# Two-layer decoder: another order of work in its relative cross-attention, and its loads in one DMA queue

## The chip, the core and the metric

The kernel runs on one NeuronCore of one Trainium2 chip. The core has TensorE (PE: matrix products and transposes into PSUM), VectorE (DVE), ScalarE (ACT), GpSimd (POOL) and SyncE (SP), which here only issues transfers, and 16 DMA engines that serve every queue. The metric is the device time of one execution in microseconds; less is better.

## The reference

Two decoder layers over `x` (16 batch elements, 112 rows, 256 wide) with a context of 375 rows. Each layer has self-attention, cross-attention and a feed-forward part, each followed by a residual sum and a layer norm. Only the second layer's cross-attention matters here: 16 heads of 64, over three pieces of the context (77 text, 16 image, 282 audio rows) with a softmax each. The text piece has relative positions, clipped at 16, in keys and values:

```python
sim = jnp.einsum('bihd,bjhd->bhij', q, k) * SCALE
dist = jnp.clip(jnp.arange(TEXT)[None, :] - jnp.arange(nq)[:, None], -MAXREL, MAXREL) + MAXREL
k2 = rel_k[dist]
sim = sim + jnp.einsum('bihd,ijd->bhij', q, k2) * SCALE
attn = jax.nn.softmax(sim, axis=-1)
out = jnp.einsum('bhij,bjhd->bihd', attn, v)
out = out + jnp.einsum('bhij,ijd->bihd', attn, rel_v[dist])
...
out = out + stream(Wk_ip, Wv_ip, ctx_i) * (jnp.tanh(alpha) + 1.0)
out = out + stream(Wk_ap, Wv_ap, ctx_a) * (jnp.tanh(beta) + 1.0)
out = out.reshape(b, nq, INNER)
return out @ Wo + bo
```

## The kernel before

The program is six stages, one after the other, with a barrier between them. The fifth, `cross_attention_relative` (tiles named `l1xa_`), lies between about 1438 and 2020 us of the profile. Keys and values of all batch elements were projected long before and lie in scratch memory in HBM.

Work is cut into quads: four heads of one batch element `b`, four quads to an element, 64 in all, numbered `n`. Every engine runs one loop over `n` in an order that is written out by hand; they are coupled by semaphores. Quad `n` goes through these steps:

- TensorE: scores of the quad's two pairs of heads (L2160) into four PSUM banks of their own.
- VectorE: `row_max` (L2342 to L2349) adds the relative scores `skew` to the text columns and takes row maxima; ScalarE: `exponentials` (L2283) with sums; VectorE: `invert` (L2357); GpSimd: `normalise` (L2430), twelve multiplications per quad.
- SyncE: `turn_band` stores the text probabilities to scratch (L2090), waits for it, and reads them back skewed (L2094), so that they are sorted by distance. VectorE's `sum_low` (L2369, L2373) sums what lies beyond the clip.
- Three quads later TensorE transposes the probabilities (`turn_probs`, L2170), VectorE copies each of the four out of PSUM (`take_turned`, L2364); four quads later TensorE multiplies by the values (`weigh_values`, L2188) and ScalarE copies the result (`take_out`, L2293).

Once per element there is more: a transpose of `x` (L2124), the query projection in two calls (`project_q`, L2135; `take_q` on ScalarE, L2258), the relative scores of the keys (`relative_keys`, L2147; copied by ScalarE's `take_rel`, L2267; stored and read back skewed by SyncE's `turn_rel`, L2081 and L2085), the output projection (`project_out`, L2197), and on VectorE `add_residual` with the statistics (L2380, L133, L135), on GpSimd the reciprocal root of the variance (`norm.gpsimd`, L145, L147, after `normalise` of the element's first quad), and on VectorE `norm.apply` (L139), which waits for that root.

All of TensorE's small results (x, query, relative keys, transposes, output) go through three PSUM banks `ps_r`. The list `uses` gives their order; use `i` takes bank `i % 3` and waits until use `i - 3` has been copied out:

```python
i = place[u]
if i >= BANKS:
    wait_taken(pe, uses[i - BANKS])
return ps_r[i % BANKS]
```

The keys (`load_k`, four transfers of 375 KB per element) and values (`load_v`, six transfers, 1.5 MB) are issued by ScalarE, in its own queue; everything else by SyncE.

## Time and profile before

| | |
|---|---|
| median of 3 runs | 2193.06 us (2190.76 to 2203.31) |
| profiled execution | 2172.25 us, span 2170.4 us |
| busy over the span | PE 1856.5, DVE 1346.0, ACT 1031.0, POOL 790.1 us |
| mean granted clock of TensorE | 0.937 |
| HBM traffic | 94.42 MB read, 76.28 MB written |

Busy time is what instructions occupied on an engine; TensorE's ends are modelled. Shares over the whole span mix six stages, so the stage is read by stretches and by the timeline.

### The profile page before, as it was taken

The numbers are of one execution on the slowest core, as the hardware profiler recorded it, in microseconds if no ns is written. First come the engines' busy times: TensorE is split into PE (matmuls) and PEld (weight loads), VectorE is DVE, ScalarE is ACT, GpSimd is POOL, SyncE is SP. The second block draws the span as 40 slices with busy tenths as digits, with TensorE's granted clock in tenths as the row PEclk, the third lists the DMA queues.
The fourth block names the chain that finished last, engine by engine and source line by source line (L and its number), as shares of the span: only waits on it lengthen the run. The fifth ranks groups of instructions, "written<-read, shape, count | busy, mean of one in ns | idle before, by whom it ended". The sixth has DMA issues, their size and how long they took to land. (4 is left out here: it accounts for less than half of the span.)

```text
span 2170.4 us, 47757 instructions
## 1 busy us (share of the span) xinstructions
PE 1856.5 (86%) x15940; PEld 1443.0 (66%) x15940; DVE 1346.0 (62%) x5243; ACT 1031.0 (48%) x3514; POOL 790.1 (36%) x1329
## 2 busy tenths in 40 slices
PE   4999999999647888888588799967888898888698
PEld 3676766767424555555588699955667676766587
DVE  2888888888523444543577566636776767777422
ACT  1555555555302333333433366637666666665143
POOL 2444444444301111110011233317666667667122
PEclk9999999999768999997799899988999999999899
DMA  8522323232223222220000000035666667665200
GB/s 256 180 91 99 120 94 124 85 106 100 77 70 92 55 60 65 56 51 8 1 2 1 1 2 2 2 84 134 160 156 152 153 148 171 147 157 126 82 16 18
DMA packets 215848, 190.21 MB, mean 88 GB/s; under 512 B 148360, under 2 KB 190228, under 8 KB 215604
## 3 DMA queue, kind: packets, MB, share of 16 engines
q1 hardware_dynamic: 199028, 138.00, 22.9%
q10 hardware_dynamic: 16576, 49.16, 8.6%
q8 instruction: 128, 2.10, 0.4%
q14 instruction: 116, 0.95, 0.1%
HBM read 94.42 MB, written 76.28 MB: 79 GB/s over the span
## 5 line engine op out<-in xcount | busy, mean ns | idle before, releaser
L2430 POOL TENSOR_SCALAR l1xa_probs<-l1xa_probs,l1xa_inverse,l1xa_gain 112x282 f32<-112x282 f32 (+2 forms) x768 | 341.0, 463 | 197.8 <-DVE l1xa_inverse L2357 197.8
L1559 DVE TENSOR_REDUCE l0xa_neg_max<-l0xa_ps_r 112x2 f32<-112x750 f32 x128 | 114.3, 936 | 174.4 <-PE l0xa_ps_r L1390 174.3
L2283 ACT ACTIVATE l1xa_probs<-l1xa_ps_s,l1xa_neg_max 112x282 f32<-112x282 f32 (+1 forms) x512 | 192.7, 389 | 0.0
L1053 DVE MATCH_REPLACE8 l0sa_left<-l0sa_top,l0sa_left 112x112 f32<-112x112 f32 x768 | 190.6, 260 | 0.3 <-issue 0.2
L2364 DVE COPY l1xa_probsT<-l1xa_ps_r 128x448 f32<-128x448 f32 x256 | 145.3, 609 | 18.4 <-PE l1xa_ps_r L2170 17.6
L2170 PE MATMUL l1xa_ps_r<-all_ident,l1xa_probs 112*96 112x112 f32 (+2 forms) x1024 | 133.1, 277 | 25.9 <-issue 13.5
L1051 DVE MAX8 l0sa_top<-l0sa_left 112x8 f32<-112x112 f32 x768 | 153.2, 262 | 0.0
L1102 POOL TENSOR_SCALAR l0sa_taken<-l0sa_left 112x448 f32<-112x448 f32 x64 | 85.3, 1333 | 178.7 <-DVE l0sa_left L1053 148.5
L2160 PE MATMUL l1xa_ps_s<-l1xa_kT,l1xa_q 64*112 64x375 f32 x512 | 108.4, 521 | 48.6 <-ACT l1xa_probs L2283 48.6
L2283 ACT ACTIVATE l1xa_probs<-l1xa_text,l1xa_neg_max 112x77 f32<-112x77 f32 x256 | 93.7, 366 | 108.6 <-DVE l1xa_neg_max L2349 108.6
L890 PE MATMUL l0sa_ps_c<-l0sa_audio,ctxp_w_k_audio 128*128 128x282 f32 x512 | 141.5, 407 | 2.0 <-ACT l0sa_values L1009 2.0
L2170 PEld LDWEIGHTS l1xa_ps_r<-all_ident,l1xa_probs 112*96 112x96 f32 (+2 forms) x1024 | 107.8, 157 | 47.7 <-DVE l1xa_probsT L2364 19.2
L898 PE MATMUL l0sa_ps_c<-ctxp_w_v_audio,l0sa_audio 128*126 128x512 f32 (+1 forms) x288 | 136.9, 599 | 0.0
L1390 PE MATMUL l0xa_ps_r<-l0xa_k_strip,l0xa_q_strip 16*112 16x375 f32 x512 | 70.1, 620 | 73.2 <-DMA l0xa_q_strip<-l0xa_qT 61.7
L1517 ACT ACTIVATE l0xa_probsT<-l0xa_ps_r 125x672 f32<-125x672 f32 x128 | 86.5, 728 | 70.3 <-PE l0xa_ps_r L1405 70.2
L2188 PEld LDWEIGHTS l1xa_ps_o<-l1xa_probsT,l1xa_v 96*64 96x64 f32 (+2 forms) x2048 | 101.0, 138 | 25.3 <-issue 17.2
L2188 PE MATMUL l1xa_ps_o<-l1xa_probsT,l1xa_v 96*64 96x112 f32 (+2 forms) x2048 | 115.0, 265 | 3.1 <-DVE l1xa_probsT L2364 1.7
L1009 ACT COPY l0sa_values<-l0sa_ps_c 126x512 f32<-126x512 f32 (+4 forms) x100 | 58.4, 584 | 111.4 <-PE l0sa_ps_c L898 100.5
L2283 ACT ACTIVATION_READ_ACCUMULATOR l1xa_probs<-l1xa_ps_s,l1xa_neg_max 112x1 f32 x512 | 108.5, 212 | 0.0
L2346 DVE TENSOR_REDUCE l1xa_neg_max<-l1xa_ps_s 112x2 f32<-112x564 f32 (+1 forms) x256 | 106.6, 458 | 0.1
L890 PEld LDWEIGHTS l0sa_ps_c<-l0sa_audio,ctxp_w_k_audio 128*128 128x128 f32 x512 | 90.7, 190 | 19.3 <-ACT l0sa_values L1009 2.9
L2160 PEld LDWEIGHTS l1xa_ps_s<-l1xa_kT,l1xa_q 64*112 64x112 f32 x512 | 38.6, 175 | 90.2 <-ACT l1xa_probs L2283 51.5
(259 smaller groups left out, 4377.8 us busy)
## 6 DMA issues: line engine op xcount, KB each, us to landing
scratch_k<-l0sa_keys SPq DMA_DIRECT2D x32, 750.0 KB, 4.1
l1xa_kT<-scratch_k ACTq DMA_DIRECT2D x64, 375.0 KB, 4.8
scratch_v_audio<-l0sa_values SPq DMA_DIRECT2D x32, 504.0 KB
scratch_rel<-l1xa_rel SPq DMA_DIRECT2D x32, 444.5 KB, 4.2
l1xa_v<-scratch_v_audio ACTq DMA_DIRECT2D x32, 384.0 KB
l1xa_skew<-scratch_rel SPq DMA_DIRECT2D x32, 269.5 KB, 5.8
scratch_spread<-l1xa_probs SPq DMA_DIRECT2D x64, 134.8 KB, 5.3
l0xa_context<-in_ctxT SPq DMA_DIRECT2D x16, 375.0 KB, 3.8
```

The source lines that it names most:

```text
L890: last = nc.tensor.matmul(out[:, 0:AUD], keys_of["w_k_audio"][:, c, i * P:(i + 1) * P], audio[:, g % 2, c, j * AUD:(j + 1) * AUD], start=( ...
L898: last = nc.tensor.matmul(out[:rows, :], source[:, c, lo:lo + rows], wide[:, c, j * 512:(j + 1) * 512], start=(c == 0), stop=(c == EC - 1))
L1051: ins = nc.vector.max(top8[:, n % 2, i, r, :], source[:, n % 2, i, :])
L1053: ins = nc.vector.match_replace(left[:, n % 2, i, :], top8[:, n % 2, i, r, :], source[:, n % 2, i, :], TAKEN)
L1559: nc.vector.tensor_reduce(neg_max[:, b % 2, first:first + NQ + 1:NQ], banks(("query", n, half))[:S, :, 0:CTX], AX_X, ALU.max, negate=True) ...
L2160: last = nc.tensor.matmul(ps_s[:S, 2 * p + odd, 0:CTX], q[rows, b % 2, m, :], kT[rows, b % 2, m, :], start=True, stop=True, tile_position= ...
L2170: last = nc.tensor.transpose(out[:width, t * S:(t + 1) * S], probs[:, n % PROBS, h, at:at + width], ident[:S, :S])
L2188: last = nc.tensor.matmul(ps_o[row:row + DH, at:at + S], v[:width, b % 2, t, h * DH:(h + 1) * DH], probsT[:width, n % TURNED, 2 * p + odd, ...
L2283: last = nc.scalar.activation(probs[:, n % PROBS, h, to:end], sources[j], ACT.Exp, bias=neg_max[:, n % 2, j, h:h + 1], accum_out=total[:, ...
L2346: nc.vector.tensor_reduce(neg_max[:, n % 2, j, 2 * p:2 * p + 2], here[:, :, lo:hi], AX_X, ALU.max, negate=True)
L2364: nc.vector.tensor_copy(probsT[:, n % TURNED, h].rearrange("p t s -> p (t s)"), bank(("turn", n, h))[:, 0:NCH * S]).then_inc(taken_dve, 1)
L2430: last = nc.gpsimd.tensor_scalar(at, at, inverse[:, n % 2, j, h:h + 1], gain[:, j:j + 1], ALU.mult, ALU.mult)
```

## The change

It touches the order of the fifth stage alone; no arithmetic is added or taken away.

- The output projection's eight products are issued as four at the end of quad 3 and four after the scores of the next quad 0, before the values. The residual sum on VectorE moves up to directly behind that quad's row maxima.
- The query projection's two halves stand in quads 1 and 2 in place of both in quad 1, and the relative keys wait only for the half that they read.
- ScalarE copies the relative keys between the two pairs of exponentials, not ahead of both.
- All loads of keys and values are issued by SyncE, at the head of each turn of its loop.

```diff
-            if b + 1 < B and quad == 1:
-                uses += [("q", b + 1, 0), ("q", b + 1, 1)]
-            if b >= 2 and quad == 0:
-                uses += [("out", b - 2, 0)]
-        uses += [("out", B - 1, 0)]
+            if b + 1 < B and 1 <= quad <= 2:
+                uses += [("q", b + 1, quad - 1)]
+            if b >= 1 and quad == 3:
+                uses += [("out", b - 1, 0)]
...
@@ block.sync (load_k and load_v are the same functions, with sp for act)
+            for quad in range(NQ):
+                load_k(0, quad)
             sp.wait_ge(rel_v_ready, 1)
...
             turn_rel(0, 0)
             turn_rel(0, 1)
+            for piece in range(NCH):
+                load_v(0, piece)
             for n in range(QUADS):
                 b, quad = n // NQ, n % NQ
+                if quad == 0 and b >= 1:
+                    load_v(b, 0)
+                if quad == 1 and b >= 1:
+                    load_v(b, 1)
+                if quad == 2 and b >= 1:
+                    load_v(b, 2)
+                    load_v(b, 3)
+                if b + 1 < B:
+                    load_k(b + 1, quad)
                 if b + 1 < B and quad >= 2:
                     turn_rel(b + 1, quad - 2)
                 if n >= 1:
...
@@ block.tensor
-                for j in range(2):
-                    wait_taken(pe, ("q", b, j))
+                wait_taken(pe, ("q", b, half))
...
-            def project_out(b):
-                pe.wait_ge(out_taken, NQ * (b + 1))
-                out = begin(("out", b, 0))
-                for m in range(NP):
+            def project_out(b, half):
+                pe.wait_ge(out_taken, NQ * b + 2 * half + 2)
+                out = begin(("out", b, 0)) if half == 0 else bank(("out", b, 0))
+                for m in range(4 * half, 4 * half + 4):
...
+                if b >= 2 and quad == 0:
+                    project_out(b - 2, 1)
                 if b + 1 < B and quad >= 2:
                     relative_keys(b + 1, quad - 2)
...
-                if b + 1 < B and quad == 1:
-                    project_q(b + 1, 0)
-                    project_q(b + 1, 1)
-                if b >= 2 and quad == 0:
-                    project_out(b - 2)
-            project_out(B - 1)
+                if b + 1 < B and 1 <= quad <= 2:
+                    project_q(b + 1, quad - 1)
+                if b >= 1 and quad == 3:
+                    project_out(b - 1, 0)
+            project_out(B - 1, 1)
...
@@ block.scalar
-            for quad in range(NQ):
-                load_k(0, quad)
...
-            for piece in range(NCH):
-                load_v(0, piece)
             for n in range(QUADS + AV_LAG):
                 b, quad = n // NQ, n % NQ
+                if n < QUADS:
+                    exponentials(n, 0)
                 if b + 1 < B and quad >= 2:
                     take_rel(b + 1, 2 * quad - 4)
                     take_rel(b + 1, 2 * quad - 3)
                 if n < QUADS:
-                    exponentials(n, 0)
                     exponentials(n, 1)
                 if n >= AV_LAG:
                     take_out(n - AV_LAG)
...
@@ block.vector
                 if n < QUADS:
                     row_max(n, 0)
                     row_max(n, 1)
+                if b >= 2 and quad == 0:
+                    add_residual(b - 2)
                 if b >= 2 and quad == 1:
                     norm.apply(nc, dve, b - 2)
...
-                if b >= 2 and quad == 0:
-                    add_residual(b - 2)
```

On TensorE, around the start of quad 0 of element 2 (`ps_s` are scores, `ps_o` the values' product, `ps_r` the three shared banks, `w_o` the output weights), this stands before:

```order
L2170 MATMUL l1xa_ps_r<-all_ident,l1xa_probs 90x112
L2160 MATMUL l1xa_ps_s<-l1xa_kT,l1xa_q 112x375 x4
L2188 MATMUL l1xa_ps_o<-l1xa_probsT,l1xa_v 64x112 x16
L2170 MATMUL l1xa_ps_r<-all_ident,l1xa_probs 125x112
L2170 MATMUL l1xa_ps_r<-all_ident,l1xa_probs 96x112 x2
```

and this now:

```order
L2202 MATMUL l1xa_ps_r<-all_ident,l1xa_probs 90x112
L2229 MATMUL l1xa_ps_r<-l1xa_w_o,l1xa_outT 112x256 x4
L2192 MATMUL l1xa_ps_s<-l1xa_kT,l1xa_q 112x375 x4
L2229 MATMUL l1xa_ps_r<-l1xa_w_o,l1xa_outT 112x256 x4
L2220 MATMUL l1xa_ps_o<-l1xa_probsT,l1xa_v 64x112 x16
```

The output projection of the element before last has moved from the end of quad 0 to both sides of its scores.

On VectorE, quad 0 and the beginning of quad 1, from the last row maximum on. Before:

```order
L2349 TENSOR_REDUCE l1xa_neg_max<-l1xa_text 112x2
L2369 TENSOR_TENSOR l1xa_low_part<-l1xa_probs,l1xa_low 112x308
L2373 TENSOR_REDUCE l1xa_probs<-l1xa_low_part 112x4
L2364 COPY l1xa_probsT<-l1xa_ps_r 128x448 x2
L2357 RECIPROCAL l1xa_inverse<-l1xa_total 112x3x2
L2364 COPY l1xa_probsT<-l1xa_ps_r 128x448 x2
L2357 RECIPROCAL l1xa_inverse<-l1xa_total 112x3x2
L2380 TENSOR_TENSOR l1xa_z<-l1xa_ps_r,l1xa_x_bias 112x256
L133 BN_STATS l1xa_stats<-l1xa_z 112x6
L135 BN_AGGR l1xa_mean_var<-l1xa_stats 112x2
```

and now:

```order
L2349 TENSOR_REDUCE l1xa_neg_max<-l1xa_text 112x2
L2380 TENSOR_TENSOR l1xa_z<-l1xa_ps_r,l1xa_x_bias 112x256
L133 BN_STATS l1xa_stats<-l1xa_z 112x6
L135 BN_AGGR l1xa_mean_var<-l1xa_stats 112x2
L2369 TENSOR_TENSOR l1xa_low_part<-l1xa_probs,l1xa_low 112x308
L2373 TENSOR_REDUCE l1xa_probs<-l1xa_low_part 112x4
L2364 COPY l1xa_probsT<-l1xa_ps_r 128x448 x2
L2357 RECIPROCAL l1xa_inverse<-l1xa_total 112x3x2
```

The residual sum and its statistics now stand ahead of the low sum, the copies and both reciprocals of quad 0. `norm.apply` (L139) follows the two row maxima of quad 1 in both kernels.

On SyncE's queue, one turn of the loop for quad 2 and one for quad 3. Before:

```order
L2081 DMA scratch_rel<-l1xa_rel 112x8x127
L2085 DMA l1xa_skew<-scratch_rel 112x8x77
L2090 DMA scratch_spread<-l1xa_probs 448x1x77
L2094 DMA l1xa_probs<-scratch_spread 112x4x31
L2081 DMA scratch_rel<-l1xa_rel 112x8x127
```

and now:

```order
L2090 DMA l1xa_v<-scratch_v_audio 96x1024
L2090 DMA l1xa_v<-scratch_v_audio 80x1024
L2092 DMA l1xa_v<-scratch_v_audio 10x1024
L2077 DMA l1xa_kT<-scratch_k 128x750
L2101 DMA scratch_rel<-l1xa_rel 112x8x127
L2105 DMA l1xa_skew<-scratch_rel 112x8x77
L2110 DMA scratch_spread<-l1xa_probs 448x1x77
L2114 DMA l1xa_probs<-scratch_spread 112x4x31
L2077 DMA l1xa_kT<-scratch_k 128x750
L2101 DMA scratch_rel<-l1xa_rel 112x8x127
```

The loads have come in at the head of each turn, ahead of the stores for which SyncE waits.

## Rows read from the trace of the kernel before

**Rows 1.** Stretch of one batch element: length, busy us and instructions by engine, clock, DMA share, GB/s
```profile
1603.80:1638.00 34.20, 30.40 (x310) 23.61 (x306) 24.34 (x69) 22.19 (x107) 22.67 (x52) 1.00 0.64 157
```

**Rows 2.** Timeline of TensorE: start us, us, engine, line, operation, [idle before <-releaser]
```profile
1706.58 1.52 PE L2160 MATMUL l1xa_ps_s<-l1xa_kT,l1xa_q 64*112 64x375 f32 x8
...
1736.43 0.41 PE L2124 MATMUL l1xa_ps_r<-all_ident,all_x 112*128 112x112 f32 x2
...
1737.12 3.68 PE L2197 MATMUL l1xa_ps_r<-l1xa_w_o,l1xa_outT 128*112 128x256 f32 x16 [0.28 <-DVE l1xa_probsT L2364]
...
1740.73 1.52 PE L2160 MATMUL l1xa_ps_s<-l1xa_kT,l1xa_q 64*112 64x375 f32 x8
...
1744.91 2.07 PE L2170 MATMUL l1xa_ps_r<-all_ident,l1xa_probs 112*125 112x112 f32 x16 [0.97 <-issue]
...
1746.96 3.80 PE L2135 MATMUL l1xa_ps_r<-l1xa_xT,l1xa_w_q 128*128 128x112 f32 x32
...
1750.69 1.52 PE L2160 MATMUL l1xa_ps_s<-l1xa_kT,l1xa_q 64*112 64x375 f32 x8
...
1753.00 1.76 PE L2188 MATMUL l1xa_ps_o<-l1xa_probsT,l1xa_v 125*64 125x112 f32 x32
...
1756.64 0.89 PE L2160 MATMUL l1xa_ps_s<-l1xa_kT,l1xa_q 64*112 64x375 f32 x4
```

**Rows 3.** Timeline of VectorE, slots 1 and 2
```profile
1740.84 0.42 DVE L2380 TENSOR_TENSOR l1xa_z<-l1xa_ps_r,l1xa_x_bias 112x256 f32<-112x256 f32 x1 [3.23 <-PE l1xa_ps_r L2197]
...
1741.97 0.28 DVE L2342 TENSOR_TENSOR l1xa_text<-l1xa_ps_s,l1xa_skew 112x154 f32<-112x154 f32 x1
...
1744.33 0.40 DVE L139 TENSOR_SCALAR all_x<-l1xa_z,l1xa_mean_var,l1xa_rstd 112x256 f32<-112x256 f32 x1
...
1746.73 0.18 DVE L2357 RECIPROCAL l1xa_inverse<-l1xa_total 112x6 f32<-112x6 f32 x1
...
1754.02 0.47 DVE L2369 TENSOR_TENSOR l1xa_low_part<-l1xa_probs,l1xa_low 112x308 f32<-112x308 f32 x1
```

**Rows 4.** Timelines of GpSimd (three rows) and ScalarE (two rows)
```profile
1742.25 0.23 POOL L145 TENSOR_SCALAR l1xa_rstd<-l1xa_mean_var 112x1 f32<-112x1 f32 x1 [0.37 <-DVE l1xa_mean_var L135]
...
1742.56 0.57 POOL L147 TENSOR_TENSOR l1xa_rstd<-l1xa_rstd,all_minus_half 112x1 f32<-112x1 f32 x1
...
1747.12 5.20 POOL L2430 TENSOR_SCALAR l1xa_probs<-l1xa_probs,l1xa_inverse,l1xa_gain 112x282 f32<-112x282 f32 x12 [3.30 <-DVE l1xa_inverse L2357]
...
1760.30 1.07 ACT L2267 COPY l1xa_rel<-l1xa_ps_r 112x508 f32<-112x508 f32 x2 [1.50 <-PE l1xa_ps_r L2147]
...
1765.52 0.48 ACT L2293 ACTIVATE l1xa_outT<-l1xa_ps_o,l1xa_last_vT 128x224 f32<-128x224 f32 x1
```

**Rows 5.** Timeline of SyncE's DMA queue: start and length of the issue
```profile
1742.87 0.30 SPq L2094 DMA_DIRECT2D l1xa_probs<-scratch_spread  x1
...
1746.22 0.30 SPq L2094 DMA_DIRECT2D l1xa_probs<-scratch_spread  x1
...
1751.28 0.30 SPq L2094 DMA_DIRECT2D l1xa_probs<-scratch_spread  x1
```

**Rows 6.** SyncE's waits and ScalarE's DMA queue, 1500 to 1980 us
```profile
SPq L2094 <- DMA scratch_spread<-l1xa_probs: 259.3, 55, 7.3
...
SPq L2080 <- ACT l1xa_rel L2267: 35.3, 14, 4.3
...
q10 hardware_dynamic: 14537, 43.08, 34.0%
```

**Rows 7.** Page, DMA issues: count, KB each, median us to landing
```profile
scratch_rel<-l1xa_rel SPq DMA_DIRECT2D x32, 444.5 KB, 4.2
...
l1xa_skew<-scratch_rel SPq DMA_DIRECT2D x32, 269.5 KB, 5.8
```

**Rows 8.** Timeline at the stage's start
```profile
1455.53 0.33 SPq L2085 DMA_DIRECT2D l1xa_skew<-scratch_rel  x1
...
1463.65 0.32 DVE L2342 TENSOR_TENSOR l1xa_text<-l1xa_ps_s,l1xa_skew 112x154 f32<-112x154 f32 x1 [23.04 <-DMA l1xa_skew<-scratch_rel]
```

More of the change, by code:

```diff
@@ L2073, in _, with load_k, load_v @@
         def _(sp):
+            def load_k(b, quad):
+                if b >= 2 and quad == 0:
+                    sp.wait_ge(scores_raw, NP * (b - 1))
+                pairs = slice(2 * quad, 2 * quad + 2)
+                sp.dma_start(kT[:, b % 2, pairs, :], store["k"][b, :, pairs, :]).then_inc(k_loaded[b % 2][quad], 16)
+            def load_v(b, piece):
+                if b >= 2 and piece == 0:
+                    sp.wait_ge(av_done, NQ * (b - 1))
+                to, t, au, done = v[:, b % 2], b * TEXT, b * AUD, v_loaded[b % 2]
+                if piece == 0:
+                    sp.dma_start(to[0:TEXT, 0, :], store["v_text"][t:t + TEXT, :]).then_inc(done, 16)
+                    sp.dma_start(to[IMG_AT:AUD_AT, 0, :], store["v_image"][b * IMG:(b + 1) * IMG, :]).then_inc(done, 16)
+                    return
+                at, rows = CHUNKS[piece]
+                au += at - AUD_AT
+                whole = rows // 16 * 16
+                sp.dma_start(to[0:whole, piece, :], store["v_audio"][au:au + whole, :]).then_inc(done, 16)
+                if whole < rows:
+                    sp.dma_start(to[whole:rows, piece, :], store["v_audio"][au + whole:au + rows, :]).then_inc(done, 16)
             def turn_rel(b, half):
@@ L2400, in _ @@
                     row_max(n, 1)
+                if b >= 2 and quad == 0:
+                    add_residual(b - 2)
                 if b >= 2 and quad == 1:
@@ L2415, in _ @@
                     invert(n, 1)
-                if b >= 2 and quad == 0:
-                    add_residual(b - 2)
             add_residual(B - 1)
```

37 lines of the change are left out of this document (5 added, 32 removed).

## The prediction

> **What bounds the kernel now.** I read the page first: of six stages one after the other, only the fifth, the relative cross-attention, is touched, so everything else is taken as fixed. Inside it I read stretches, then the timeline of one batch element on each engine, then what SyncE's queue waits for.
>
> The stretch of one batch element [rows 1] shows TensorE busy 30.40 of 34.20 us at a granted clock of 1.00, VectorE 24.3, GpSimd 22.7, ScalarE 22.2. TensorE is nearly full, but not quite. Its timeline [rows 2] gives the period: the scores of quad 1 start at 1706.58 and again at 1740.73, 34.15 us later. Call the four quads of a batch element slots 0 to 3. In [rows 2] the reader sees slot 1 run from 1740.73 to 1750.69 (9.96 us), with 0.97 us in which the transposes wait for "issue", right after SyncE's band load at 1742.87 [rows 5]. So that wait is for the band.
>
> SyncE's queue is the second near-bound. Every step on it (store to scratch, wait, load back skewed) is serial. In 480 us it waited 259.3 us for the probabilities' stores alone, and only 35.3 us in 14 waits for ScalarE [rows 6], 2.5 us per batch element. So it is occupied for about 34.15 - 2.5 = 31.6 us of each 34.15.
>
> **The change, part by part.** I lay out the new period slot by slot, with X the start of a slot's scores on TensorE.
>
> Unit costs from [rows 2]: eight score matmuls 1.45 us (the row's 1.52 less its overlap with the next), scores and relative keys together 1753.00 - 1750.69 = 2.31, values and transposes 1756.64 - 1753.00 = 3.64, query projection 3.73 for both halves, so 1.87 each, output projection 1740.73 - 1737.12 = 3.61, so 1.8 each half, x transpose about 0.5. TensorE's work is the same in total, so splitting removes nothing by itself. What it can remove are TensorE's waits, 34.20 - 30.40 = 3.8 us per batch element.
>
> Slot 0 has scores 1.45, output half two 1.8, values and transposes 3.64, x 0.5: **7.4 us**. The long single output projection no longer stands ahead of the next scores.
>
> Slots 2 and 3: the copies of the relative keys now stand behind the first pair of exponentials. From the end of the copies (1760.30 + 1.07) to the output copy at 1765.52, ScalarE needs 4.15 us for both pairs [rows 4], 2.1 for one. The first row maximum is done about 2.1 us after X (half of the 3.33 us from 1750.69 to the low sum at 1754.02 [rows 3], and the scores' own latency), so exponentials end at 4.3 and the copies at 5.4. The third transpose needs the bank that the second copy frees; it would otherwise begin at 2.31 + 1.76 + two transposes = 5.0. That costs about 0.45 us. Slot 2 is 2.31 + 3.64 + 0.45 + 1.87 = **8.3**, slot 3 the same with 1.8 for an output half, **8.2**. What the copies cost ScalarE is hidden: its loop of 4.2 + 1.07 + row maximum is under 7 us.
>
> Slot 1 holds what I think decides. Unhindered it is 9.96 - 0.97 - 1.87 = 7.1 us, or 7.6 with the last transpose's wait for a VectorE copy. But VectorE applies the normalisation of element b-2 in it, directly after the second row maximum, 3.3 us after X. It waits for the reciprocal root that GpSimd computes after it has normalised all of slot 0. When is that? In slot 0 VectorE reads: 3.33 us of row maxima, then the moved residual sum and statistics (1740.84 to 1741.97, 1.13 us), then low sum, two copies and the reciprocal (1744.33 to 1746.73 less the apply, 2.1 us) [rows 3]: the first reciprocal at 6.6 us after X. GpSimd starts 0.39 later (1746.73 to 1747.12), needs 5.20 for its twelve operations, and from 1742.25 to 1743.13, 0.9, for the root [rows 4]: 13.1 us after the slot's start. Now slot 0 lasts 7.4, so this is 5.7 us into slot 1, while VectorE asks at 3.3. **A new wait of 2.4 us.** Before, slot 0 ended with 4.3 us of x and projection (1736.43 to 1740.73 [rows 2]) in which GpSimd worked on, and the apply at 1744.33 found the root ready since 1743.13 [rows 3, 4]. Queued behind the waiting apply on VectorE are the low sum, all four copies out of the transpose banks and both reciprocals. TensorE's last transpose and then its query projection wait for those banks. So slot 1 becomes 7.6 + 2.5 = **10.1**. The same wait covers the band: it may land 2 us later free.
>
> Sum: 7.4 + 10.1 + 8.3 + 8.2 = 34.0 us against 34.15. My slot sums can err by 0.4, mostly upward (small waits that I don't see), so I take 34.2. Over 14 elements that is between -2 and +6 us, taken as +1.
>
> **Loads in one queue.** ScalarE's ten load issues per element go to SyncE. On ScalarE they cost nothing (the sequencer issues them while exponentials run), so nothing is gained there. On SyncE an issue of a load takes about 0.30 us, as in the rows of [rows 5], 3.0 for the ten, and the transfers now stand ahead of the waited ones in one queue. A spread round trip with little beside it takes 3.35 us (1742.87 to 1746.22); with 0.76 MB of loads issued just ahead in the other queue 5.06 (1746.22 to 1751.28), 1.7 more. Chain alone: four round trips 13.4, two relative-key stores of 4.2 [rows 7] and 0.35 issue 9.1, skewed loads' data about 1 each (an estimate from their size against the spread's), 24.5. The loads add 3.07 MB at 1.7 us per 0.76 MB, 6.9, and up to 3 of issue: 34.4 at the middle. Low end 31.4 (issue hidden). High end: all their queue time in series, 34.0% of 480 us over 14 [rows 6] = 11.7, so 36.2. The middle is within 0.3 of the other bound; I charge nothing more, as slot 1's new wait gives the bands room, and the biggest group (v pieces 2, 3 and k, 1.1 MB) is issued where SyncE idled for ScalarE.
>
> The Trainium skill, "DMA: Bandwidth & Descriptors", section "Issuing engines are not separate DMA queues", says that all queues run on the same 16 DMA engines and a second issuing engine saves only the sequencer's issue time. By that rule SyncE's occupation would be 31.6 + 3.0 = 34.6 us with everything else as it is, 0.45 over the period of now, +6 us in 14 elements; it speaks against this edit, though little. That the queues share the engines the trace bears out: the 1.7 us above were lost to loads of the other queue.
>
> **Ends.** At the start the first skewed load, issued 1455.53, let VectorE go only at 1463.65, 8.1 us [rows 8], with all value loads beside it; its median is 5.8 [rows 7]. The value loads now follow both halves: -2.3 us (bounds 0 and -4). The keys' loads now stand ahead of the placement of the relative values, which ran beside them anyway: 0. At the end half of the last projection runs earlier: -1.8. Together -4.
>
> Total: +1 - 4 = -3 us. The profiled execution took 2172.25 (span 2170.4), the median of three is 2193.06, 1% above; the difference is carried over: **2190 us** (a profile near 2169).
>
> **Rivals.**
> A, *the root is in time and the queue hides the loads* (I mis-timed GpSimd): slot 1 is 7.6, the period 31.6, but then SyncE binds near 33.4. Gain 0.75 to 2.5 us on 14 elements and the ends: -15 to -39, 2154 to 2178. For it: TensorE's 3.8 idle us. Against: three rows that add up to 13.1.
> B, *SyncE's queue becomes the bound*: every waited store lands behind loads. Between the middle and the high end, 35.4: +1.25 x 14 - 4 = +14, 2207. It decides (slower by over 0.5%, 11 us) from 35.2 on. For it: only 2.5 us of idleness now. Against: today's stores already share the engines with these loads; a spread after v pieces waits 1.7 more today.
> C, SyncE's queue is full by issue time alone: ten issues of 0.30 on 31.6 us, 34.6: +6 - 4 = +2, 2195. For it: the shares above; against: part of the issues falls into SyncE's 2.5 idle us. This is the rule of the page named above.
>
> **How the numbers follow.** A measurement of this kernel tells about 0.5% (11 us) from no change. Forecast 0.47, A 0.18, B 0.20, C 0.15. Faster: most of A and a little of the forecast, 0.19. Slower: B and a tail of C and forecast (more such waits), 0.24. Same 0.57. Range: forecast's own 2182 to 2200; with part of A and B, 2173 to 2209.
>
> **What would show it.** VectorE: the apply (its helper's line) waits 2 to 3 us for GpSimd's root, 14 times; GpSimd's own wait unchanged. TensorE: scores of a slot back to back, its waits for exponentials gone, and a wait in slot 1 for VectorE's copy. ScalarE: no wait ahead of the copies of the relative keys. SyncE: waits for ScalarE under 1 us per element, spreads of 4 to 6 us. Period 33.8 to 34.6. I am wrong if the apply doesn't wait; if waits for the band grow beyond 1 us per element, it is B.

## The result

The changed kernel takes 2210.12 us (median of 13 runs, 2204.69 to 2215.88), the kernel before 2193.36 (13 runs): a ratio of 1.0061, 95% interval 1.0039 to 1.0082. It is slower, by 16.8 us. The forecast was 2190 with a range of 2173 to 2209, so the result lies outside it.

The profiled execution of the changed kernel took 2210.69 us, its span is 2208.9. Its page, of which these are the busy times, the engines' busy tenths for TensorE and the granted clock in 40 slices, and SyncE's queue:

```profile
span 2208.9 us, 47726 instructions
...
PE 1888.7 (86%) x15940; PEld 1477.2 (67%) x15940; DVE 1356.0 (61%) x5243; ACT 1031.0 (47%) x3514; POOL 780.2 (35%) x1329
...
PE   3999999999648888877788799968989898988698
...
PEclk9999999999768899887899899978989999898899
...
q1 hardware_dynamic: 215604, 187.16, 30.4%
```

Instructions are nearly the same in number, yet TensorE is busy 32 us longer than before (1856.5): the same matmuls run slower, so the clock must be looked at. One element on TensorE answers to [rows 2] (start, duration, idle before it and its releaser):

```profile
1718.21 1.52 PE L2192 MATMUL l1xa_ps_s<-l1xa_kT,l1xa_q 64*112 64x375 f32 x8
...
1721.36 1.44 PE L2202 MATMUL l1xa_ps_r<-all_ident,l1xa_probs 112*125 112x112 f32 x12
1726.57 1.11 PE L2202 MATMUL l1xa_ps_r<-all_ident,l1xa_probs 112*125 112x112 f32 x4 [3.77 <-DVE l1xa_probsT L2364]
1727.47 3.62 PE L2168 MATMUL l1xa_ps_r<-l1xa_xT,l1xa_w_q 128*128 128x112 f32 x16
1731.03 2.19 PE L2192 MATMUL l1xa_ps_s<-l1xa_kT,l1xa_q 64*112 64x375 f32 x8
...
1738.09 2.04 PE L2168 MATMUL l1xa_ps_r<-l1xa_xT,l1xa_w_q 128*128 128x112 f32 x16
1740.06 1.52 PE L2192 MATMUL l1xa_ps_s<-l1xa_kT,l1xa_q 64*112 64x375 f32 x8
...
1748.43 1.52 PE L2192 MATMUL l1xa_ps_s<-l1xa_kT,l1xa_q 64*112 64x375 f32 x8
...
1755.73 1.52 PE L2192 MATMUL l1xa_ps_s<-l1xa_kT,l1xa_q 64*112 64x375 f32 x8
```

Slot 1 (from 1718.21) takes 12.82 us, slot 2 9.03, slot 3 8.37, slot 0 7.30: 37.5 us for an element. TensorE stands 3.77 us ahead of the fourth transpose group; behind that gap the same 16 matmuls of a query half take 3.62 us, and 2.04 in slot 2. What it waits for is VectorE, and VectorE for GpSimd (a row answering to [rows 3], then the sums over 1500 to 2000 us: us, times, longest):

```profile
1761.69 0.81 DVE L139 TENSOR_SCALAR all_x<-l1xa_z,l1xa_mean_var,l1xa_rstd 112x256 f32<-112x256 f32 x1 [2.54 <-POOL l1xa_rstd L147]
```

```profile
PE l1xa_ps_r L2202 <- DVE l1xa_probsT L2364: 37.3, 12, 3.8
DVE all_x L139 <- POOL l1xa_rstd L147: 33.0, 13, 2.5
```

The stretches, with the columns of [rows 1]: the whole element, the time behind the gap in this element and in the next, and slot 0.

```profile
1718.20:1755.70 37.50, 32.98 (x307) 26.21 (x306) 25.07 (x69) 22.27 (x107) 22.09 (x52) 0.91 0.57 144
1726.50:1731.00 4.50, 4.43 (x20) 4.26 (x20) 1.87 (x6) 0.00 (x0) 3.64 (x9) 0.50 0.79 219
1764.10:1768.50 4.40, 4.40 (x20) 4.25 (x20) 1.79 (x5) 0.00 (x0) 3.62 (x9) 0.50 0.73 217
1748.40:1755.70 7.30, 7.30 (x67) 5.36 (x66) 5.88 (x17) 4.73 (x25) 3.54 (x10) 1.00 0.55 145
```

The granted clock is 0.50 (1.2 GHz) behind the gap and 1.00 (2.4 GHz) elsewhere. So it is in each of the last twelve elements, for 6.8 us of each on average; the element of the kernel before in [rows 1] had 1.00 throughout, and over its last twelve it was 0.50 for 0.3 us of each on average. SyncE's waits over the same 500 us, answering to [rows 6], and the landing times of [rows 7]:

```profile
SPq L2114 <- DMA scratch_spread<-l1xa_probs: 197.2, 54, 5.3
SPq L2105 <- DMA scratch_rel<-l1xa_rel: 127.8, 26, 7.0
SPq L2100 <- ACT l1xa_rel L2280: 34.1, 12, 4.6
```

```profile
scratch_rel<-l1xa_rel SPq DMA_DIRECT2D x32, 444.5 KB, 5.4
...
l1xa_skew<-scratch_rel SPq DMA_DIRECT2D x32, 269.5 KB, 3.1
```

SyncE still waits 34.1 us for ScalarE, 2.8 each time, so as the kernel stands its queue is not full: TensorE's slots set the period.

### The profile page after: what moved, and what is told of

Same layout as the page of the kernel before. It is cut to its first block and busy times, and to the rows that moved or that the text cites. A ratio compares the mean times of both kernels' runs of the same rounds, so it can differ in the third digit from the quotient of the medians.

```text
span 2208.9 us, 47726 instructions
## 1 busy us (share of the span) xinstructions
PE 1888.7 (86%) x15940; PEld 1477.2 (67%) x15940; DVE 1356.0 (61%) x5243; ACT 1031.0 (47%) x3514; POOL 780.2 (35%) x1329
## 5 line engine op out<-in xcount | busy, mean ns | idle before, releaser
L2430 POOL TENSOR_SCALAR l1xa_probs<-l1xa_probs,l1xa_inverse,l1xa_gain 112x282 f32<-112x282 f32 (+2 forms) x768 | 332.3, 451 | 249.7 <-DVE l1xa_inverse L2357 249.7
L2202 PE MATMUL l1xa_ps_r<-all_ident,l1xa_probs 112*96 112x112 f32 (+2 forms) x1024 | 143.7, 288 | 69.5 <-DVE l1xa_probsT L2364 41.7
L2202 PEld LDWEIGHTS l1xa_ps_r<-all_ident,l1xa_probs 112*96 112x96 f32 (+2 forms) x1024 | 112.3, 165 | 93.9 <-DVE l1xa_probsT L2364 47.5
L2342 DVE TENSOR_TENSOR l1xa_text<-l1xa_ps_s,l1xa_skew 112x154 f32<-112x154 f32 x128 | 40.0, 313 | 116.5 <-PE l1xa_ps_s L2192 98.4
## 6 DMA issues: line engine op xcount, KB each, us to landing
l1xa_skew<-scratch_rel SPq DMA_DIRECT2D x32, 269.5 KB, 3.1
```

The costliest lines, as they stand in the source:

```text
L2202: last = nc.tensor.transpose(out[:width, t * S:(t + 1) * S], probs[:, n % PROBS, h, at:at + width], ident[:S, :S])
L2430: last = nc.gpsimd.tensor_scalar(at, at, inverse[:, n % 2, j, h:h + 1], gain[:, j:j + 1], ALU.mult, ALU.mult)
```

## All kernels in one table

Ratios are to runs of the kernel before on the same chip. The period is the mean of the last twelve distances between TensorE's transposes of `x`, one per element, in the profile. The last two columns are means over these twelve elements: TensorE's waits in slot 1 ("band" where the row names "issue" and a band load of SyncE ends there, "copy" where it names VectorE's copy) and the time at a granted clock of 0.50. Single elements differ: in the changed kernel slot 1 waits 3.2 to 3.8 us in all, five times for the copy alone, elsewhere for the band first.

| kernel | ratio (95%) | period us | TensorE waits in slot 1 for, us | clock 0.50, us per element |
|---|---|---|---|---|
| before, profile shown above | 1 | 34.5 | band 0.8, copy 0.5 | 0.3 |
| before, another profile | 1.0014 (0.9993-1.0035) | 35.3 | band 0.6, copy 0.7 | 0.9 |
| **changed** | 1.0061 (1.0039-1.0082) | 37.4 | band 0.9, copy 2.8 | 6.8 |
| root_first | 1.0053 (1.0034-1.0072) | 36.9 | band 3.2, copy 0.1 | 6.0 |
| loads_on_act | 1.0131 (1.0108-1.0154) | 37.4 | band 1.2, copy 2.4 | 6.8 |
| root_first_act | 0.986 (0.9827-0.9893) | 33.0 | band 0.4, copy 0.9 | 1.4 |
| apply_last_act | 0.9912 (0.9879-0.9944) | 34.2 | band 1.1, copy 1.0 | 2.8 |
| wait_but_busy | 1.0061 (1.0039-1.0083) | 36.9 | band 1.3 | 0.9 |
| busy_act | 1.0176 (1.0137-1.0216) | 38.6 | band 2.2 | 2.8 |
| busy8_act | 1.0046 (1.0023-1.0069) | 35.7 | band 1.2, copy 0.8 | 1.7 |
| out_only | 1.0185 (1.0151-1.0219) | 38.2 | band 4.3, copy 0.5 | 7.1 |
| out_root | 1.0212 (1.0179-1.0245) | 39.5 | band 6.1 | 8.5 |
| loads_only | 1.0026 (1.0006-1.0046) | 36.0 | band 0.5, copy 0.8 | 2.0 |
| rel_q | 0.9935 (0.991-0.9961) | 33.8 | band 0.8, copy 0.6 | 0.6 |
| rel_ahead | 0.99 (0.9865-0.9936) | 34.1 | band 1.7, copy 1.0 | 3.1 |
| two_queues | 0.991 (0.9885-0.9936) | 34.7 | band 0.3, copy 1.6 | 4.0 |
| root_first_band | 0.995 (0.9929-0.997) | 35.2 | copy 0.8 | 2.4 |
| out_root_band | 0.9792 (0.9757-0.9826) | 32.1 | copy 0.8 | 0 |
| before_band | 0.9929 (0.9903-0.9955) | 34.8 | copy 1.0 | 0.3 |
| **all_band** | 0.9754 (0.973-0.9779) | 32.0 | copy 0.8 | 0 |

The second profile of the kernel before matters: the one that the forecast read was 1% under its kernel's median, and its period of 34.5 was 0.8 us under the other's. Between this other profile (span 2187.2) and that of the changed kernel, 20.4 of 21.7 us lie inside the stage (first to last matmul of it: 598.1 and 618.5 us).

## Experiments: the wait and the queue

**root_first** moves GpSimd's root ahead of `normalise` in slot 0:

```diff
                 b, quad = n // NQ, n % NQ
+                if quad == 0 and b >= 2:
+                    norm.gpsimd(nc, pool, b - 2, passed_pool)
                 normalise(n, 0)
                 normalise(n, 1)
...
                 if quad == 0 and b >= 2:
-                    norm.gpsimd(nc, pool, b - 2, passed_pool)
                     add_bias(b - 1)
```

> The changed kernel with one move on GpSimd: in a slot 0 the root of the variance (norm.gpsimd of the element before last) is issued ahead of normalise(n, 0) instead of behind normalise(n, 1). Theory (the wait and the clock it costs): VectorE's apply in slot 1 waits for nothing, TensorE's wait of 3 to 4 us ahead of the fourth transpose group of slot 1 falls under 1 us, the granted clock stays 1.00 in slot 1, the apply takes 0.4 us instead of 0.8 since add_bias no longer lies beside it. Slot 1 falls from 12.8 us to 7.6 to 8.5, the period from 37.5 us to 32.5 to 34, over 14 elements some 50 to 70 us less than the changed kernel: 2140 to 2165 us, and under the kernel before. Rival (SyncE's queue is the bound, its chain 34.4 us per element): the apply's wait goes, but the period stays over 34.4 us, with more wait for the band in other slots: 2185 to 2200 us. Rival (the wait cost only its own 2.4 us): 14 x 2.4 = 34 us less, about 2176 us, the period near 35.

Measured: 1.0053, no gain that can be told. The apply's wait is gone and the apply takes 0.41 us again, but TensorE stands in slot 1 for nearly as long (3.3 us on average for 3.7 in the changed kernel), now for the band (TensorE, then SyncE's queue, then SyncE's waits over 1500 to 1980 us):

```profile
1712.87 1.52 PE L2192 MATMUL l1xa_ps_s<-l1xa_kT,l1xa_q 64*112 64x375 f32 x8
...
1720.52 3.38 PE L2202 MATMUL l1xa_ps_r<-all_ident,l1xa_probs 112*125 112x112 f32 x16 [4.43 <-issue]
1723.70 2.74 PE L2168 MATMUL l1xa_ps_r<-l1xa_xT,l1xa_w_q 128*128 128x112 f32 x16
```

```profile
1714.31 0.30 SPq L2105 DMA_DIRECT2D l1xa_skew<-scratch_rel  x1
1714.66 0.57 SPq L2110 DMA_DIRECT2D scratch_spread<-l1xa_probs  x1
1718.54 0.31 SPq L2114 DMA_DIRECT2D l1xa_probs<-scratch_spread  x1
```

```profile
SPq L2114 <- DMA scratch_spread<-l1xa_probs: 189.3, 52, 5.1
SPq L2105 <- DMA scratch_rel<-l1xa_rel: 151.9, 26, 7.8
SPq L2110 <- POOL l1xa_probs L2430: 2.3, 3, 1.2
```

The band load is issued 5.7 us into slot 1 and lands 2 us later; the clock falls behind this gap too. SyncE waits for almost nobody any more (2.3 us for GpSimd in 480), only for its own stores: with all loads in it, its chain as the transfers stand there is 36.9 us long, and the rival "SyncE's queue" held here.

**loads_on_act** puts `load_k` and `load_v` back into ScalarE's queue, at the places of the kernel before; **root_first_act** does both. The loads' move, cut to its core:

```diff
@@ block.sync
-                if b + 1 < B:
-                    load_k(b + 1, quad)
@@ block.scalar
+                if b + 1 < B:
+                    load_k(b + 1, quad)
```

> The changed kernel with the kT and v loads put back into ScalarE's queue; the projection, query and rel moves stay. Theory (the wait in slot 1): the apply still waits 2.4 us and the clock still falls; ScalarE issues nine loads of about 0.05 to 0.1 us each again. Period within 0.5 us of 37.5: 2203 to 2218 us. Rival (SyncE's queue is the bound): SyncE is relieved of nine issues, 3.3 us per element, and the period falls by 2 to 3.3 us: 2163 to 2182 us. The start of the stage would lose the 5 to 6 us it gained by either theory, since loads lie ahead of ScalarE's first work again or beside the skew.

> Both at once: the root ahead of normalise on GpSimd, and the kT and v loads back in ScalarE's queue. So far each alone left a period near 37: with the wait and the low clock TensorE's slots add up to 37.5 us, and with the wait gone SyncE's chain (it waits for nothing but its own transfers) adds up to 36.6 to 37.0. Theory (two bounds that lie beside each other, each hidden by the other): with both gone the period falls to 32.5 to 34.5 us, set by TensorE's slots at full clock (about 32 us) or SyncE's chain without the nine issues (36.8 less 3.5 = 33.3 us); 14 elements by 3 to 4.5 us against root_first are 42 to 63 us, less the 5 to 8 us that the start of the stage loses with the loads on ScalarE: 2140 to 2165 us, under the kernel before. Rival (a third bound near 37 us, such as GpSimd's normalise or the transfers themselves on the 16 engines): period 36 to 37.5, 2190 to 2215 us.

Measured: 1.0131 and 0.986. Of the four combinations only the one without both has a short period: 37.4, 36.9, 37.4 and 33.0 us. Two bounds stood half a microsecond apart, each hidden by the other. The kernel with the loads alone moved is slower than the changed one by 0.7% at the same period; its first two full elements take 81.5 us instead of 73.9, 7.6 us. That is all of the difference in time (2216.77 and 2210.12); the rest of the 0.7% lies in the kernel before, which took 2187.18 us beside the one and 2193.36 beside the other. The expected issues of 0.05 to 0.1 us on ScalarE were wrong: its ten loads take 0.49 us each.

The Trainium skill says in "DMA: Bandwidth & Descriptors", section "Issuing engines are not separate DMA queues", that a second issuing engine saves only the sequencer's time of initiating a transfer, usually small beside the transfer. The runs agree on the size: ten load issues in root_first's queue add up to 4.6 us per element, and moving them away took the period from 36.9 to 33.0, 3.9 us. It is not small here, because SyncE's waits are serial.

**apply_last_act** takes the wait away in the other manner, on VectorE, with GpSimd as in the changed kernel and the loads on ScalarE:

```diff
-                if b >= 2 and quad == 1:
-                    norm.apply(nc, dve, b - 2)
                 if 2 <= n < QUADS + 2:
                     sum_low(n - 2)
...
                     invert(n, 1)
+                if b >= 2 and quad == 1:
+                    norm.apply(nc, dve, b - 2)
```

> The changed kernel with the loads in ScalarE's queue and the wait taken away in another manner: GpSimd's root stays behind normalise, and VectorE's apply moves to the end of slot 1, behind invert(n, 1). Theory (it is the wait ahead of TensorE's copies that costs, wherever GpSimd's root lies): the period is 32 to 33.5 us as with the root first, a ratio of 0.984 to 0.990. Rival (GpSimd's work behind normalise delays the spread stores, which is what costs): period 35 or more, ratio 1.000 or more.

Measured: 0.9912, period 34.2 with single elements of 36 and 38 us; a little over the expected end, but against 37.4 with the wait it bears out that the wait costs wherever GpSimd's root lies.

## Experiments: the clock

**wait_but_busy** feeds TensorE in the gap (`FILL` = 20):

```diff
                 for h in range(4):
                     out = begin(("turn", n, h))
+                    if h == 2 and (n + T_LAG) % NQ == 1 and n + T_LAG >= 2 * NQ and n + T_LAG < QUADS:
+                        for i in range(FILL):
+                            nc.tensor.matmul(out[:, 0:S], ident[:, :], w_q[:, 0, 0:S], start=True, stop=True)
```

> The changed kernel with the wait left as it is, but TensorE fed: 20 matmuls of 112 columns on the identity into the bank of the third transpose group of slot 1, ahead of those transposes, which overwrite them (2.4 us if each takes 0.12 us as a transpose does); they add work and change no result. They lie in the time in which TensorE stood for VectorE. Theory (the clock falls because TensorE stands still): the granted clock in slot 1 stays 1.00, the query half takes 2.0 us instead of 3.6 and the transposes 0.65 instead of 1.11, the period falls by 2 to 3 us from 37.5, 28 to 45 us less than the changed kernel: 2165 to 2182 us. Rival (the clock is lowered by the load over a longer stretch and has nothing to do with this gap): clock in slot 1 0.5 as before or lower elsewhere, time the same or up to 10 us more: 2210 to 2220 us.

Measured: 1.0061, period 36.9, not the gain expected. It proved nothing about the clock's price: SyncE's chain was next, and the feed took 4.63 us, not 2.4 (each counts as two matmuls in the trace, x40). The clock did stay at full speed behind it in ten of the twelve elements, with the query half at 1.95 us. **busy_act** is the same with the loads on ScalarE.

> The changed kernel with the wait kept, the loads in ScalarE's queue (so that SyncE's chain is no bound) and TensorE fed 20 matmuls in the time in which it stood for VectorE. This prices the clock alone: against the same kernel without the 20 matmuls, whose period is 37.5. Theory: the transposes and the query half behind the wait run at full clock, 0.5 + 1.6 + 0.6 us less, the fed matmuls cost nothing on the path, so the period is 34.5 to 35.2; over 14 elements 32 to 42 us less than that kernel's ratio of 1.013, so a ratio of 0.993 to 0.999. Rival (the wait itself is all, the clock costs little): period 37 to 37.5, ratio 1.01 or more.

Measured: 1.0176, period 38.6, which neither theory (0.993 to 0.999) nor rival (a period of 37 to 37.5) had: the feed took up to 6.9 us, 6.26 in the element looked at, where the band's wait had lowered the clock before it, and itself became the bound. **busy8_act** has `FILL` = 8 and the loads on ScalarE.

> The changed kernel with the loads on ScalarE and the wait kept, TensorE fed 8 matmuls of 112 columns in the gap, not 20: the 20 took 4.6 us at full clock and 6.3 at half, longer than the gap of 2.4 to 2.8 us, so that kernel could not price the clock. Eight take 1.9 us at full clock. Theory (a gap of under 1.5 us leaves the granted clock at 1.00, and 2.7 us of slot 1 come back): period 34.8 to 36, ratio 0.996 to 1.004 against 1.013 without the feed. Rival (the band's wait ahead of the first transposes, 1.0 to 1.3 us, lowers the clock in any case): the fed matmuls run at half clock, 2.5 us, and the period stays 37 to 38, ratio 1.010 to 1.018.

Measured: 1.0046 against 1.0131 without the feed. Seven of the twelve elements take 35.0 us, like this one:

```profile
1731.79 1.02 PE L2172 MATMUL l1xa_ps_r<-all_ident,l1xa_probs 112*125 112x112 f32 x8 [0.74 <-issue]
1732.65 1.95 PE L2170 MATMUL l1xa_ps_r<-l1xa_w_q,all_ident 128*128 128x112 f32 x16
1734.43 0.56 PE L2172 MATMUL l1xa_ps_r<-all_ident,l1xa_probs 112*125 112x112 f32 x4
1736.21 0.65 PE L2172 MATMUL l1xa_ps_r<-all_ident,l1xa_probs 112*125 112x112 f32 x4 [1.21 <-DVE l1xa_probsT L2368]
1736.83 2.01 PE L2135 MATMUL l1xa_ps_r<-l1xa_xT,l1xa_w_q 128*128 128x112 f32 x16
```

```profile
1731.70:1740.10 8.40, 7.09 (x56) 6.10 (x58) 4.36 (x11) 3.67 (x18) 5.78 (x13) 1.00 0.47 123
```

The apply still waits (36.9 us in 15 times over the stage, as without the feed), the gap is filled, the clock is 1.00, and the element takes 35.0 us instead of 37.5: **the clock behind the gap costs 2.5 us in such an element**, as much as the forecast's whole wait. In the other five the clock falls in spite of the feed, in three of them behind a wait for the band of 2.1 to 2.4 us ahead of it, and they take 36.3 to 37.8 us; so the mean gain is 1.7 us. Useless work made the kernel faster.

## Experiments: the parts alone

On the kernel before: **out_only** has the projection in halves with `add_residual` moved; **loads_only** the loads on SyncE; **rel_q** the rel copies between the exponentials and the query over two slots, the same diff lines as in the change.

> The kernel before with the output projection in two halves alone (add_residual in slot 0 ahead of the copies, as in the changed kernel). Theory (the wait is made by this part alone): VectorE's apply waits 2 to 2.5 us for GpSimd's root in slot 1, TensorE stands 3 us and more ahead of the fourth transpose group, its granted clock falls to 0.50 for the transposes and the query projection behind them (all 32 of its matmuls, which now lie there: 3.8 us at full clock, up to 7 at half). The period grows from 35.2 us (the kernel before in its usual execution) to 38.5 to 42: 45 to 90 us more, 2235 to 2280 us. Rival (the wait is covered by what slots 2 and 3 wait for ScalarE anyway): period within 1 us of before, 2180 to 2200 us.

> The kernel before with all kT and v loads in SyncE's queue alone. Theory (SyncE's chain with the loads is 36.6 us or more): its waits for ScalarE's rel vanish, the band is what TensorE waits for, the period is 36.5 to 37.5 us against 35.2, 18 to 32 us more over 14 elements, less some 6 us at the start: 2197 to 2215 us. Rival (SyncE has 3 us of slack per element in the kernel before, as it waits that long for ScalarE): period as before, and the start gains: 2178 to 2186 us.

> The kernel before with two parts alone: the rel copies between the two exponentials, and the query projection over slots 1 and 2. Loads stay on ScalarE and the output projection in one piece. Theory: neither of the two bounds is touched (no wait for the root, SyncE's chain near 33.3 us), and TensorE no longer waits 0.99 us for ScalarE in slots 2 and 3, which is 2.0 us per element of 35.2, so the period falls to 33.3 to 34.2: 14 to 27 us less, 2160 to 2174 us. Rival (these waits only move to the band or the banks): period 35 or more, 2183 to 2195 us.

Measured: 1.0185, 1.0026 and 0.9935. The halves cost 2%. The loads cost little, 0.3%, between the theory (a period of 36.5 to 37.5; it is 36.0) and the rival. Rel and query gain 0.6%, as the theory had it. In out_only the apply waits 2.5 us and the clock falls as expected, but TensorE's wait is for the band (52.5 us in 13 times), which the theory did not have. **out_root** removes the apply's wait from it (root first):

> The kernel before with two parts: the output projection in two halves, and GpSimd's root first. Loads on ScalarE, rel copies and query projection as before. With the halves alone the period was 38 us. Theory (the halves cost nothing by themselves, all of it is the wait and its clock): the period falls to 34 to 35.5, a ratio of 0.992 to 1.002. Rival (the halves cost something of their own, the banks or the earlier use of outT): period 36.5 or more, ratio 1.008 or more.

Measured: 1.0212, the rival. The theory of the root falls here; the halves cost by another way. SyncE's queue and ScalarE's (ACTq) around slot 1, which starts at 1696.97:

```profile
1690.58 0.53 SPq L2080 DMA_DIRECT2D scratch_rel<-l1xa_rel  x1
1695.13 0.30 SPq L2084 DMA_DIRECT2D l1xa_skew<-scratch_rel  x1
1695.48 1.21 SPq L2089 DMA_DIRECT2D scratch_spread<-l1xa_probs  x1
1702.38 0.31 SPq L2093 DMA_DIRECT2D l1xa_probs<-scratch_spread  x1
```

```profile
1694.85 0.31 ACTq L2243 DMA_DIRECT2D l1xa_v<-scratch_v_text  x1
...
1695.58 1.03 ACTq L2236 DMA_DIRECT2D l1xa_kT<-scratch_k  x1
1701.74 0.31 ACTq L2249 DMA_DIRECT2D l1xa_v<-scratch_v_audio  x1
```

```profile
1706.76 3.38 PE L2169 MATMUL l1xa_ps_r<-all_ident,l1xa_probs 112*125 112x112 f32 x16 [6.58 <-issue]
```

The band that slot 1 needs is that of quad 2, whose probabilities are ready early. But SyncE takes it in order behind quad 3's rel store and its landing (4.5 us). Its own store then runs beside slot 0's loads (6.9 us to the next issue), and its load back beside slot 1's (4.4 us). With the halves, slot 1 starts 6.4 us after the rel store was issued; with the projection in one piece it is 8.6 us (1707.60 to 1716.24 in the other profile of before), as slot 0 then holds the whole projection (3.68 us) and two waits of 1 us. So the root and the band are late for one reason: the halves make slot 0 shorter (11.1 us to 7.3), and slot 1 asks for both earlier than they can be ready.

## Experiments: the order of band and rel store

**root_first_band** and **out_root_band** are root_first and out_root with this; **before_band** and **all_band** the kernel before and root_first_act with it:

```diff
+                if n >= 1 and quad == 3:
+                    turn_band(n - 1)
                 if b + 1 < B and quad >= 2:
                     turn_rel(b + 1, quad - 2)
-                if n >= 1:
+                if n >= 1 and quad != 3:
                     turn_band(n - 1)
```

> The changed kernel with the root first (ratio 1.005, period 37.0, TensorE waiting 3.8 to 4.4 us in slot 1 for the band), and in slots 3 SyncE takes the spread store and the band of the quad before ahead of the rel store and its skew instead of behind them. Both readings of the band's wait in slot 1 are still open. Reading 1 (the sum: with all loads in its queue SyncE never waits for anybody, its own chain is 36.6 to 37 us per element): the order does not matter, the period stays 36 to 37.5, ratio 1.000 to 1.010. Reading 2 (the order: the band of quad 2 is late in slot 1 because it stands behind the rel store of slot 3, about 5 us of landing): the band comes early, period 33 to 35, ratio 0.98 to 0.995.

> The kernel before with the output projection in halves and the root first (ratio 1.021, TensorE waiting 5 to 6.6 us in slot 1 for the band while SyncE waits 5.9 us per element for ScalarE's rel copies), and in slots 3 the spread store and band ahead of the rel store. Reading 2 (order and latency): here SyncE has time, so the wait for the band goes or falls under 1.5 us and the period falls from 39.8 to 35 to 36.5, ratio 0.995 to 1.008. Rival (the skew, now later, becomes what VectorE's row max waits for, or the transfers collide as before): period 38 or more, ratio 1.015 or more.

Measured: 0.995 and 0.9792. In out_root_band all twelve elements take 32.1 us, far below the 35 to 36.5 expected, where out_root took 39.5; its band waits are gone from TensorE, only 0.76 us for a copy is left:

```profile
1701.05 1.44 PE L2171 MATMUL l1xa_ps_r<-all_ident,l1xa_probs 112*125 112x112 f32 x12
1703.26 0.65 PE L2171 MATMUL l1xa_ps_r<-all_ident,l1xa_probs 112*125 112x112 f32 x4 [0.76 <-DVE l1xa_probsT L2368]
```

Both readings of the band's wait hold a part. With the loads on ScalarE the order was all of it. With them on SyncE the order gives 1.7 us and then the sum binds at 35.2: VectorE now waits for the skew (54.2 us, 14 times), which stands last in that queue.

> The kernel before with one move: in slots 3 the spread store and band ahead of the rel store. With halves and root besides, this gave 0.979. The kernel before waits 1.0 to 1.2 us for the band in slot 1 in most elements and has a period of 35.2 (usual) with TensorE at 34.15 in its best. Theory (the late band is a bound of the kernel before too, only by less, since its slot 1 comes some us later): the period falls to 33 to 34.2, ratio 0.982 to 0.994, and the halves of the projection are worth the rest. Rival (its band is not late enough to matter, the waits for the out bank and for VectorE decide): ratio 0.996 to 1.003.

> The changed kernel with three moves: the root first, the loads on ScalarE, and in slots 3 the spread store and band ahead of the rel store. Each bound found so far is gone: the root's wait, the loads in SyncE's queue and the late band. Theory: TensorE's own work is what is left, 32.98 us per element busy in the changed kernel less about 2.7 for the clock, with the short waits for ScalarE's rel copies gone from 2 x 0.98 to 2 x 0.37: a period of 31.5 to 32.1 with none longer, a ratio of 0.970 to 0.980, the fastest of all. Rival (the skew, now later in slot 3, makes VectorE's first row max of the next slot wait, with less slack than in the kernel with the old order of rel copies and query): a ratio of 0.983 to 0.990, no better than without the move.

Measured: 0.9929 and 0.9754, the ratios as the theory had them. The order gains 0.7% in the kernel before too, but its period, 34.8, is above the expected 33 to 34.2, and slot 1 still waits 1.0 us, now for the copy: of the 12 us by which the stage is shorter than in the other profile of before, half lie in the twelve elements and 4 behind the last quad. all_band has the lowest ratio, 2144.30 us against 2197.95 of the kernel before; its element:

```profile
1697.81:1729.75 31.94, 30.44 (x307) 23.92 (x306) 24.50 (x69) 22.27 (x107) 22.61 (x52) 1.00 0.70 169
```

TensorE is busy 30.44 of 31.94 us at full clock. So the split projection does pay once nothing stands in its way: out_root_band has it and not the moves of rel and query. Those add nothing there that can be told (a period of 32.0 for 32.1, and intervals that overlap), and neither kernel has the loads in SyncE's queue.

**rel_ahead** is root_first_act with `take_rel` ahead of both exponentials again; it differs from out_root only in the query's two slots. **two_queues** is root_first_act with the first loads in SyncE's queue (`if b == 0: load_k(b + 1, quad)` and the loads ahead of the loop).

> The best kernel so far (root first, loads on ScalarE, ratio 0.986, period 32.5) with the rel copies put back ahead of both exponentials, as in the kernel before. It differs from the one with halves and root on the kernel before (ratio 1.021) only in the query projection's two slots. Reading A (the rel copies' place is what lets the halves pay, since TensorE's scores no longer wait for ScalarE in slots 2 and 3 and ScalarE's loads no longer fall beside the spread store of slot 0): the ratio is 1.01 or more. Reading B (the query projection's place does it, since with all of it in slot 1 the slots 2 and 3 come too soon after each other for the band): the ratio is 0.99 to 1.00, worse than 0.986 by the two waits of 0.99 us alone (14 x 2 = 28 us, 0.013).

> The kernel with the root first and the later loads on ScalarE, with one change: the loads of kT and v for the first element and of kT for the second, which are issued while SyncE is not yet the bound, stay in SyncE's queue. Theory: the first two elements take 35.7 and some 37 us instead of 41.0 and 39.8 (as in the changed kernel, whose loads were all in SyncE's queue), the rest keep a period of 32.0 to 33.5: 5 to 8 us less than with all loads on ScalarE, a ratio of 0.982 to 0.984 to the kernel before. Rival (the longer first elements come from what follows, not from where the first loads stand): a ratio of 0.986 as before.

Measured: 0.99, reading B: the query's place is the greater part of the step from 1.0212. And 0.991, no gain: the first two full elements took 77.2 us instead of 80.7, but what followed had a period of 34.7 for 33.0, with longer waits for the copy (1.6 us for 0.9) and more time at the low clock (4.0 us for 1.4). Why the copies come later there stays open.

**before_again** is the kernel before, profiled once more.

> The kernel before, unchanged, once more: its profiled execution took 2172 us against a median of 2193. Either theory expects 2193 within 0.3%. The profile is to show where a usual execution spends those 21 us: as a lower clock over several stages, or as a longer period of this stage (over 34.15 us).

Measured: 1.0014, and a longer period of this stage, 35.3 for 34.5, in its profile.

## Why the prediction was wrong, step by step

- *"slot 1 becomes 7.6 + 2.5 = 10.1"*: **this term failed**. The wait was there in its length and its 14 times (35.8 us; forecast 2.4 each). Slot 1 took 12.82 us. The granted clock fell to 0.50 behind the gap, so the transposes took 1.11 us instead of 0.65, the query half 3.62 instead of 2.04, and the next scores 2.19 instead of 1.52: 0.5 + 1.6 + 0.7 = 2.7 by the rows, 2.5 by busy8_act. Of this 2.1 lie in slot 1. The other 0.6 is the gap, 3.8 us here for the 3.0 of the sum, as the apply took 0.81 us instead of 0.40 [rows 3], beside GpSimd's bias sum. The forecast read the clock as 1.00 in [rows 1] and put what a gap of 3 us does to it at nothing, without a reason.
- *Slots 0, 2, 3* (7.4, 8.3, 8.2): 7.30, 9.03, 8.37. Slot 2 is off by the scores at the low clock; the others are right within 0.2. Together the four are 37.5 for the forecast's 34.0, which it took as 34.2.
- *"The same wait covers the band"*: right in direction and an argument against itself. Root and band cover each other in slot 1, so removing one gave nothing (root_first). TensorE's waits for the band came to 0.9 us per element, just under the 1 us from which the forecast would have named rival B. Rival A, with the root in time, forecast 15 to 39 us of gain; root_first had none.
- *SyncE's chain 34.4, at most 36.2*: 36.9 in root_first and 36.0 in loads_only. The load issues took 0.46 us each in root_first, not 0.30, and rel stores landed in 5.6 us (median), not 4.2. Rival B's price of 2207 is nearest to the result, but in the changed kernel SyncE waited 34.1 us for ScalarE, over the forecast's 1 us per element: B was only the next bound, and that its price is near is chance. The order within SyncE's queue was in no sum.
- *The base*: the period of 34.15 came from a profile 1% under the median. The other profile has 35.3, where elements of 36 us and more stand among ones of 34 to 35. The 21 us that were carried over are thus in part a longer period of this stage, which the changed kernel does not have on top of its own.
- *Ends*: -4 forecast, -9.7 measured. From the first transpose of `x` to the fourth the changed kernel took 86.1 us, the other profile of the kernel before 88.7: -2.6, for the -2.3 of the sum. From the scores of the last quad to the last matmul it took 28.7 us (2035.32 to 2064.00) for 35.7 (2008.45 to 2044.13): -7.0 where the sum had -1.8. Not the last projection is shorter:

```profile
2040.42 3.71 PE L2197 MATMUL l1xa_ps_r<-l1xa_w_o,l1xa_outT 128*112 128x256 f32 x16 [0.54 <-ACT l1xa_outT L2293]
```

```profile
2060.29 3.71 PE L2229 MATMUL l1xa_ps_r<-l1xa_w_o,l1xa_outT 128*112 128x256 f32 x16
```

  The first is before, the second now. But the kernel before has some 10 us at a clock of 0.50 there, the changed one none. All kernels with the halves take 28.7 to 29.3 us for this end, those without 31.7 to 38.0.
- *The sum as a whole*: between these two profiles the ends give -9.7 us, the twelve elements of the table +25.1 and the six quads behind them +5.0, together the 20.4 of the stage. Slots that are 3.2 us longer than forecast make 45 us over 14 elements; that the time is only 20 us above the forecast is luck, by the base and the ends.
- *ScalarE*: its waits ahead of the exponentials' scores are gone, 0.37 us is left at the third transpose, as forecast.

The Trainium skill, "TensorE: Matmul & The Clock Gate", section "What's actually happening", says that TensorE's clock is half by default and that activity releases it. The traces here agree: 0.50 behind the gap in all twelve elements of the changed kernel, and with the gap fed (busy8_act) 1.00 in seven of twelve; in the other five it fell in spite of the feed.

## What to carry to other kernels

Price a new gap on TensorE with what follows it at half clock: here 2.5 us on top of a wait of 2.5. When a stretch of the busiest engine gets shorter, ask what the next stretch needs and when that can be ready at the earliest. Before charging a removed wait as gain, ask what stands next behind the same instruction, and test the combinations, not the parts. In a serial DMA chain, look at which store stands ahead of the transfer that is needed first; moving one pair of transfers there was worth 0.7% alone, 1% in root_first and in root_first_act, and 4% in out_root.

## What the runs showed of the hardware

- A VectorE `tensor_scalar` of 112x256 took 0.40 us alone, 0.41 beside GpSimd's `tensor_scalar` (root_first) and 0.81 us beside a GpSimd sum of two tensors of the same size: in the changed kernel 14 of the stage's 16, in the kernel before the one that met such a sum.
- Filling TensorE's gap with 8 dummy matmuls, 1.95 us, made the kernel 0.85% faster (1.0131 to 1.0046); 20 of them, 4.6 to 6.9 us, made it 0.45% slower (1.0176).
- A skewed load (269.5 KB), always in SyncE's queue, landed in 5.8 us in the kernel before, in 3.1 in the changed kernel and with the loads' move alone (loads_only), but also in 3.3 with the loads on ScalarE (loads_on_act). So the loads' queue does not decide it; that it goes by what is under way beside it is my reading and not shown. The rel store went the other way, 4.2 to 5.4.
